# Spectral-layer kernel: a shorter statistics chain between layers, and eight chunk buffers in the transform half

### What is the reference?

```python
for l in range(LAYERS):
    sc = _spectral_conv(h, w1r[l] + 1j * w1i[l], w2r[l] + 1j * w2i[l])   # rfft2, 2 x 16 x 16 modes, irfft2
    pw = jnp.einsum('bihw,oi->bohw', h, pw_w[l]) + pw_b[l][None, :, None, None]
    y = sc + pw
    mean = y.mean(axis=(0, 2, 3), keepdims=True)
    var = y.var(axis=(0, 2, 3), keepdims=True)
    y = (y - mean) * jax.lax.rsqrt(var + EPS)
    y = y * gamma[l][None, :, None, None] + beta[l][None, :, None, None]
    h = jax.nn.gelu(y, approximate=False)
```

### What was edited?

The statistics of the first 56 chunks are aggregated ahead of the last quad, and those of the last 8 at the end; two weighted matmuls (7/8 and 1/8) join the two parts. The reciprocal root takes three steps of two instructions instead of four of three. A GELU on a small tile stands ahead of ScalarE's wait for scale and shift. The transform half gets four more buffers, `YF[4..7]`, in the second half of the mode weights' tile, so the load of a chunk waits for the transpose of the chunk eight before it. The first eight chunks of the next pass are loaded during the last four chunks of the inverse half. The pointwise weights and the first mode weights load when all transposes of the layer are done, instead of at the sixth quad. The head takes eight buffers in its first quad, four after that.

```diff
+        YF = [YC[:, i, :] for i in range(4)] + [WM[:, 1, i * CH:(i + 1) * CH] for i in range(4)]
...
+        def second(L, phase, q, k):
+            return phase == 0 and not first(L) and k >= 4 and not (head(L) and q > 0)
...
+        def forward_chunk(L, q, k):
+            return YF[k] if second(L, 0, q, k) else YC[:, k % 4, :]
...
+            def load_forward(q, k):
+                if k < 4:
+                    load(q, k)
+                else:
+                    eng.dma_start(YF[k], ydram[q * NK + k]).then_inc(s_fl[k - 4], 16)
+
+            def forward_passes(L):
+                with eng.Fori(0, NQ - 1) as q:
                     for k in range(NK):
+                        eng.wait_ge(s_xt, XT_CREDIT + L * 64 + q * NK + k + 1)
+                        load_forward(q + 1, k)
+
+            def inverse_passes(L, store):
...
+                for k in range(NK):
+                    eng.wait_ge(s_y, Y_CREDIT + L * 64 + (NQ - 1) * NK + k + 1)
+                    if k < 4:
+                        load(NQ - 1, k + 4)
+                    else:
+                        eng.nop().then_inc(s_pace, 1)
+                        eng.wait_ge(s_st[k % 4], ST_CREDIT + L * 16 * STORED + STORED)
+                        load_forward(0, k - 4)
+                        eng.wait_ge(s_st[k % 4], ST_CREDIT + L * 16 * STORED + 2 * STORED)
+                        load_forward(0, k)
+                    store(NQ - 1, k)
...
-                    next_pass(L)
-                    passes(s_xt, XT_CREDIT + L * 64, 1, between=weights)
+                    forward_passes(L)
+                    eng.wait_ge(s_xt, XT_CREDIT + L * 64 + 64)
+                    eng.nop().then_inc(s_pace, 1)
+                    weights()
...
+                pe.wait_ge(s_aw, 2)
                 pe.wait_ge(s_sm, L * SMALL + 1)
-                pe.matmul(psT[0][:, 0:1], AV[:, :], MV[:, 0:1], start=True, stop=True).then_inc(s_av, 1)
-                pe.wait_ge(s_sm, L * SMALL + 4)
-                pe.matmul(psT[0][:, 1:2], AV[:, :], MV[:, 4:5], start=True, stop=True).then_inc(s_av, 1)
+                pe.matmul(psT[0][:, 0:1], AV[:, 0, :], MV[:, 0:1], start=True, stop=False)
+                pe.wait_ge(s_sm, L * SMALL + 2)
+                pe.matmul(psT[0][:, 0:1], AV[:, 1, :], MV[:, 2:3], start=False, stop=True).then_inc(s_av, 1)
+                pe.wait_ge(s_sm, L * SMALL + 5)
+                pe.matmul(psT[1][:, 0:1], AV[:, 0, :], MV[:, 6:7], start=True, stop=False)
+                pe.matmul(psT[1][:, 0:1], AV[:, 1, :], MV[:, 7:8], start=False, stop=True).then_inc(s_av, 1)
...
                 if not first(L):
+                    act.activation(GS[:, :], FC1B[:, 0:1], ACT.Gelu)
                     act.wait_ge(s_ss, L)
...
+            def aggregate_bulk(L):
+                dve.wait_ge(s_bn, BN_CREDIT + L * 64 + 56)
+                dve.memset(MV[:, 15:16], 0.0)
+                dve.bn_aggr(MV[:, 0:2], BN[:, 0:BULK, :].rearrange("p n s -> p (n s)")).then_inc(s_sm, 1)
+                dve.wait_ge(s_sm, L * SMALL + 1)
...
-                step(dve.bn_aggr(MV[:, 0:2], BN[:, :, :].rearrange("p n s -> p (n s)")))
+                step(dve.bn_aggr(MV[:, 2:4], BN[:, BULK:, :].rearrange("p n s -> p (n s)")))
+                means, average = MV[:, 0:4].rearrange("p (g s) -> p g s", s=2)[:, :, 0], psT[0][:, 0:1]
                 dve.wait_ge(s_av, 2 * L + 1)
-                step(dve.tensor_copy(col(2), psT[0][:, 0:1]))
-                step(dve.tensor_tensor(col(3), col(0), col(2), ALU.subtract))
-                step(dve.scalar_tensor_tensor(out=col(4), in0=col(3), scalar=col(3), in1=col(1),
-                                              op0=ALU.mult, op1=ALU.add))
+                step(dve.tensor_tensor(MV[:, 4:6], means, average.broadcast_to((128, 2)), ALU.subtract))
+                for g in range(2):
+                    step(dve.scalar_tensor_tensor(out=col(6 + g), in0=col(4 + g), scalar=col(4 + g), in1=col(2 * g + 1),
+                                                  op0=ALU.mult, op1=ALU.add), wait=g == 1)
+                step(dve.tensor_scalar(col(8), average, -1.0, None, ALU.mult), wait=False)
...
-                for _ in range(4):
-                    step(dve.scalar_tensor_tensor(out=col(7), in0=col(6), scalar=-0.5, in1=col(6),
-                                                  op0=ALU.mult, op1=ALU.mult))
-                    step(dve.tensor_tensor(col(7), col(7), col(5), ALU.mult))
-                    step(dve.scalar_tensor_tensor(out=col(6), in0=col(7), scalar=1.5, in1=col(6),
-                                                  op0=ALU.add, op1=ALU.mult))
+                for _ in range(3):
+                    step(dve.tensor_scalar(t, y, y, x, ALU.mult, ALU.mult))
+                    step(dve.tensor_scalar(y, t, 1.5, y, ALU.subtract, ALU.mult))
...
+                aggregate_bulk(L)
                 inverse(L, 8, 0, prepare=False, following=False)
                 scale_shift(L)
```

More of the change, by code:

```diff
@@ L14 @@
 RSQRT_SEED = 0x5F3759DF
+HALF_SEED = RSQRT_SEED - (1 << 22)
 def first(L):
@@ L53, in build_tokenizer @@
         ID = sb("c_identity", [128, 128])
-        AV = sb("c_average", [128, 128])
+        AV = sb("c_average", [128, 2, 128])
         PW = sb("pointwise_w", [128, 128])
@@ L67, in build_tokenizer @@
         MV = sb("bn_small", [128, 16])
+        GS = sb("gelu_start", [128, 1])
         SS = sb("bn_scale_shift", [128, 2])
@@ L104, in build_tokenizer @@
         s_yl = [sem(f"chunk_loaded{i}") for i in range(4)]
+        s_pace = sem("sync_wait_passed")
+        s_fl = [sem(f"second_ring_loaded{i}") for i in range(4)]
         s_xl = [sem(f"image_quarter_loaded{i}") for i in range(4)]
@@ L153, in build_tokenizer @@
         s_av = sem("bn_average_done")
+        s_aw = sem("averages_weighted")
         s_ss = sem("scale_shift_ready")
@@ L169, in build_tokenizer, with head @@
         NCONST = 31
-        SMALL = 22
+        SMALL = 17
+        BULK = 7 * 16
         STORED = 48
+        def head(L):
+            return isinstance(L, int) and L == LAYERS
+        def second(L, phase, q, k):
+            return phase == 0 and not first(L) and k >= 4 and not (head(L) and q > 0)
         def loaded(L, phase, q, k):
-            return 16 * (L * 32 + (phase - 1) * 16 + q * 2 + k // 4 + 1)
+            if phase == 1:
+                return 16 * (L * 24 + q * 2 + k // 4 + 1)
+            if head(L):
+                return 16 * (L * 24 - 8 + (1 if q == 0 else q * 2 + k // 4))
+            return 16 * (L * 24 - 8 + q + 1)
+        def forward_chunk(L, q, k):
+            return YF[k] if second(L, 0, q, k) else YC[:, k % 4, :]
         def s2_bank(L, g):
@@ L201, in _ @@
             for dst, src in ((C1[:, :, :], t["c1"]), (C2[:, :, :], t["c2"]), (C3[:, :], t["c3"]),
-                             (C4[:, :], t["c4"]), (ID[:, :], t["ident"]), (AV[:, :], t["avg"]),
+                             (C4[:, :], t["c4"]), (ID[:, :], t["ident"]), (AV[:, 0, :], t["avg"]),
                              (FC0B[0:64, :], t["fc0_b"]), (FC0B[64:128, :], t["fc0_b"]),
@@ L232, in load @@
                 eng.dma_start(YC[:, k % 4, :], ydram[q * NK + k]).then_inc(s_yl[k % 4], 16)
[L234 to L240, removed]
-                    for k in range(NK):
-                        if not (last and k >= 4):
-                            eng.wait_ge(free, base + per * (q * NK + k + 1))
-                            load(q + (k + 4) // NK, (k + 4) % NK)
[L246 to L264, removed]
+            def load_forward(q, k):
[5 more added lines that the diff above has]
+                with eng.Fori(0, NQ - 1) as q:
+                    for k in range(NK):
+                        eng.wait_ge(s_xt, XT_CREDIT + L * 64 + q * NK + k + 1)
+                        load_forward(q + 1, k)
@@ new lines, in inverse_passes @@
+            def inverse_passes(L, store):
+                for k in range(4):
+                    load(0, k)
+                with eng.Fori(0, NQ - 1) as q:
+                    for k in range(NK):
+                        eng.wait_ge(s_y, Y_CREDIT + L * 64 + q * NK + k + 1)
+                        load(q + (k + 4) // NK, (k + 4) % NK)
+                        store(q, k)
+                for k in range(NK):
+                    eng.wait_ge(s_y, Y_CREDIT + L * 64 + (NQ - 1) * NK + k + 1)
[8 more added lines that the diff above has]
+                    store(NQ - 1, k)
@@ L266, in mode_weights, with head_passes @@
+            def head_passes(store):
+                for k in range(4):
+                    eng.wait_ge(s_f1, 2 * (k + 1))
+                    load(1, k)
+                store(0, NK - 1)
+                for q in range(1, NQ):
+                    for k in range(NK):
+                        if q < NQ - 1 or k < 4:
+                            eng.wait_ge(s_f1, 2 * (q * NK + k + 1))
+                            load(q + (k + 4) // NK, (k + 4) % NK)
+                        store(q, k)
             def mode_weights(L, c):
```

(75 more changed lines are left out.)

### What did one profiled run look like?

The page is one execution under the profiler, slowest core; times in us unless marked ns, Lnnn a source line. Parts: engine busy times, 40 slices in busy tenths (PEclk is TensorE's granted clock), DMA queues, the critical chain, the costliest instruction groups (busy, mean ns, idle before and its releaser), DMA issues. The chain is left out here.

```text
span 2721.5 us, 84100 instructions
## 1 busy us (share of the span) xinstructions
PE 2079.8 (76%) x33032; PEld 1332.1 (49%) x33058; DVE 1800.3 (66%) x3215; ACT 1753.5 (64%) x1969; POOL 260.1 (10%) x180
## 2 busy tenths in 40 slices
PE   2555779938779966788984787997888497888886
PEld 0233655515555533574542565553222366777775
DVE  4444458868658868847867865883000378999998
ACT  2333444446568866656885655887998246888886
POOL 0000000000000000000000000000000203544444
PEclk9788899969889987899996889998999598999999
DMA  5444469987459987666997746997453100000001
GB/s 184 151 150 149 180 231 364 358 279 262 155 217 325 362 308 254 237 236 219 355 362 244 256 146 224 359 356 261 142 164 118 33 2 1 0 0 0 0 0 23
DMA packets 198269, 521.71 MB, mean 192 GB/s; under 512 B 43548, under 2 KB 46684, under 8 KB 189916
## 3 DMA queue, kind: packets, MB, share of 16 engines
q1 hardware_dynamic: 187868, 485.63, 51.3%
q10 hardware_dynamic: 9216, 33.56, 3.2%
q0 software_dynamic: 1024, 0.27, 0.1%
HBM read 347.13 MB, written 172.23 MB: 191 GB/s over the span
## 5 line engine op out<-in xcount | busy, mean ns | idle before, releaser
L587 ACT ACTIVATE y_in<-y_in,bn_scale_shift 128x1024 f32<-128x1024 f32 x448 | 548.7, 1235 | 154.8 <-DMA y_in<-y_scratch 142.9
L756 DVE STREAM_TRANSPOSE arena<-y_in 128x1024 f32<-128x1024 f32 x256 | 305.8, 1223 | 203.4 <-ACT y_in L579 139.6
L389 PE MATMUL ps<-arena,c_w_forward 32*32 32x512 f32 x4096 | 210.7, 843 | 255.7 <-DVE mode_weights L763 132.9
L629 ACT ACTIVATE row_modes<-ps,layer_params 128x1024 f32<-128x1024 f32 x256 | 284.6, 1112 | 184.9 <-PE ps L481 148.4
L481 PEld LDWEIGHTS ps<-c_w_inverse,arena 64*128 64x128 f32 x4096 | 251.3, 189 | 209.1 <-issue 209.1
L475 PE MATMUL ps<-y_in,pointwise_w 64*64 64x512 f32 x2048 | 276.2, 608 | 41.0 <-DVE arena L799 19.5
L799 DVE STREAM_TRANSPOSE arena<-ps 128x512 f32<-128x512 f32 x256 | 250.5, 1051 | 81.2 <-PE ps L460 80.2
L481 PE MATMUL ps<-c_w_inverse,arena 64*128 64x128 f32 x4096 | 300.7, 287 | 0.0
L805 DVE BATCH_NORM_STATS2 bn_stats<-row_modes 128x512 f32 (+1 forms) x256 | 171.4, 670 | 118.8 <-ACT row_modes L629 117.1
L1121 POOL TENSOR_TENSOR tokens_normed<-tokens_normed,ffn_bias 128x768 f32<-128x768 f32 x120 | 219.0, 1825 | 232.7 <-DVE tokens_normed L1647 232.7
L1304 PE MATMUL pm<-w_ffn_centered,message_t 128*64 128x130 f32 x2880 | 188.7, 281 | 58.1 <-ACT message_t L1418 56.9
(11 more groups left out here) (186 smaller groups left out, 3336.5 us busy)
## 6 DMA issues: line engine op xcount, KB each, us to landing
y_in<-y_scratch SPq DMA_DIRECT2D x512, 512.0 KB, 5.3
mode_weights<-in_modew SPq DMA_DIRECT2D x64, 1024.0 KB, 7.3
y_scratch<-row_modes SPq DMA_DIRECT2D x256, 256.0 KB, 4.5
y_scratch<-row_modes SPq DMA_DIRECT2D x512, 128.0 KB, 4.6
y_scratch<-y_in ACTq DMA_DIRECT2D x64, 512.0 KB, 3.7
mode_weights<-x_parts SPq DMA_DIRECT2D x96, 72.0 KB
x_parts<-modes SPq DMA_DIRECT2D x12, 192.0 KB, 2.6
modes<-in_x SPq DMA_DIRECT2D x4, 384.0 KB, 4.8
```

The lines of the kernel that those rows point to most:

```text
L389: last = pe.matmul(ps1[cb][32 * j:32 * j + 32, :], C1[row, wh, :], xts[i][row, j * 32:j * 32 + 32, wh, n * 16:n * 16 + 16], start=(wh == 0 ...
L587: act.activation(YC[:, k % 4, :], YC[:, k % 4, :], ACT.Gelu, bias=SS[:, 1:2], scale=SS[:, 0:1]).then_inc(s_hc, 1)
L629: act.activation(YO[k % 4], psY[k % 2][:, :], ACT.Identity, bias=PRM[:, 2:3]).then_inc(s_ye, 1)
L756: dve.transpose(XT[i][:, k * CH:k * CH + CH], YC[:, k % 4, :]).then_inc(s_xt, 1)
```

### How long did it take before?

| | before |
|---|---|
| time, median of 3 runs | 2723.85 us (2721.59 to 2727.73) |
| profiled execution, its own time | 2723.19 us |
| its span | 2721.5 us |
| TensorE matmul busy | 2079.8 us (76%) |
| VectorE busy | 1800.3 us (66%) |
| ScalarE busy | 1753.5 us (64%) |
| chunk loads, `y_in` from `y_scratch` | 512, 512 KB each, 5.3 us to landing |
| GELU on a chunk, L587 | 448, mean 1235 ns; 142.9 us idle before it for the load |
| transpose of a chunk, L756 | 256, mean 1223 ns |

### What was predicted before the run?

VectorE, with transposes and turned sums in strict order, was taken to bound the transform half, so removed waits shorten it: 2723.85 - 16 (chain at four seams) - 45 (waits for GELU) = 2663 us, between 2644 and 2688.

### Faster or slower?

The kernel now needs 2.3% less time.

The changed kernel takes 2660.47 us (median of 4 runs, 2657.95 to 2666.52), against 2723.27 us before: a ratio of 0.9771, 95% interval 0.9759 to 0.9783. That is 62.8 us less, 2.3%. The profiled execution has a span of 2664.8 us; it is the slowest of the four, so its trace shows 56.7 us of the gain.

The account below looks back on a forecast made before the run.

Parts of the forecast that it names:

- waiting for chunk loads: Transform halves of layers 1 to 3: GELU stands for loads; eight buffers and loads four chunks earlier remove waits, 45 us.
- The chain: At four seams: most aggregation moves earlier, some eight steps fall away, one small product comes in; 4.1 us each, 16 us.
- 0.45 had been estimated: At each seam: aggregating only an eighth of the blocks at the end takes 0.45 us instead of 3.62 us.
- 0.9 had been forecast: Chain steps behind the aggregation: 1.3 us saved by dropped steps, less 0.4 us for one more small product.
- Eight dropped steps: In each seam's VectorE chain: some eight of twenty steps of 0.16 us fall away, saving 1.3 us.
- The transposes' wait for GELU: Layers 1 to 3: of 63.3 us, about 4 us of first GELUs must remain; three quarters of the other 59 go.
- the sum of 61 us: Whole kernel: 16 us from the chain at four seams plus 45 us from the transposes' waits for GELU.
- The late mode weights: After the transposes: mode weights load later, but products reading them start at 751.45, last transposes at 718.16, so hidden.
- The way to slower: Transform half: DMA rate sets waits, only 16 us go, prefetches and late weights cost time; near 2738 us, chance slower 0.03.

### Why was the prediction right?

The forecast was 2663 us, between 2644 and 2688; the kernel takes 2660.47 us, against 2723.27 us before. Its direction and its size held, and so did its main mechanism, waiting for chunk loads; what it said of why the loads came late, and of where the chain would gain, held in part.

**The main cause.** The transform half of layers 1 to 3 stood for chunk loads. They could start only when VectorE had freed one of four buffers, and once in each half they stood behind 2 MB of mode weights in the same queue. With the loads changed alone (four more buffers, eight chunks ahead, weights moved to the end) and the old statistics chain the kernel took 2678.15 us, 44.6 us less than before. In layer 1's transform half VectorE was idle for 15.9 of 127.2 us before, for 1.7 of 111.0 us after, and over the kernel ScalarE's GELU waited 37.5 us for loads instead of 142.9. By the traces the running halves of the three layers, 378.4 us before and 340.5 after, shortened by two causes of about the same size: moving the weights, with nothing else changed, took off 17.5 us, and the deeper ring on top of that 17.9 us (with four chunks loaded ahead of the seam in both kernels). These are single traces, in which some 7 us can be scatter. With the short chain and the moved weights but four buffers, and a pass's first loads issued behind all stores, the kernel took 2698.81 us, some 35 us over the full change (by the ratios to the kernel before). The four more chunks that are loaded ahead of the seam are some 11 us of this (2671.7 us without them).

**The chain, forecast at 4.1 us a seam, 16 us in all.** The chain itself came out near its size; what it gave did not. Into layer 1 the time from the last statistics to GELU fell by 5.07 us, of which 1.28 us is the table load. The Trainium skill's page "ScalarE: Activation LUTs" (section "What ACT_TABLE_LOAD costs") gives about 1283 ns for a table load; this trace agrees, 1.28 us. The early GELU on a small tile moved three of them into ScalarE's idle time. The chain itself gave 3.8 us: 3.04 us from the aggregation (3.62 to 0.58 us, where 0.45 had been estimated) and 0.74 us from the steps behind it, where 0.9 had been forecast. Eight dropped steps of 0.16 us were counted; six fell away (21 to 15), and some of the new ones are longer: the two instructions of a Newton step (one step of the reciprocal root) take 272 and 214 ns, so a Newton step from start to start costs 0.56 us against 0.58 us for three instructions before, and it was the dropped fourth step that saved.

The short chain alone took 2706.78 us, 16.0 us less than before, but this agreement with the forecast is in good part luck. In its trace the four seams gave 5.1, -0.2, 0.1 and 3.2 us, 8.3 together, and the rest came in other stages, where no run shows what the chain does. Into layers 2 and 3 the seam did not shorten at all (25.1 us from the last statistics to the first width transform, 24.9 and 25.2 before), because VectorE, whose loop branches back there, began its first transpose 6.3 to 6.7 us behind the chain instead of 3.3 to 3.4, and the late loads stood behind that. In the full change this takes 5.8 and 5.4 us, and what the seams into layers 2 and 3 gained, 4.0 and 4.9 us, came in good part from the fifth to eighth chunks, whose loads are there by then. The forecast added chain and loads as if they were independent, which the totals bear out (16.0 + 44.6 = 60.6, together 62.8) but the stages do not.

**The transposes' wait for GELU, 63.3 us, of which three quarters of 59 were counted as gone.** It fell by 37.3 us to 26.0, a little less than the 45 us. The missing part lies at two seams, where VectorE's first transpose came 5.82 and 5.35 us behind its chain, against 1.58 us into layer 1, where no branch lies between; the trace counts this as waiting for GELU. The stages together moved nearly as the sum of 61 us said: 19.6 us at the seams and the head, 37.9 us in the running halves.

**The late mode weights, taken as merely hidden.** This step of the forecast was incomplete: it looked for a cost of the move, and put its gain at nothing. They are hidden: the mode products start behind VectorE's copies before and after (3.8 us), not behind weights. But taking them out of the middle of the half was also a gain: that move alone brought 2709.11 us, 13.7 us less, because two loads of 1 MB stood ahead of the chunk loads in one queue and GELU had waited 6.5, 6.4 and 7.5 us behind them in the three layers. The total still came out, since the forecast took its 45 us from all waits for GELU, whichever held the loads up; that it gave them to the buffers alone does not fit the runs with four buffers, where the move was worth as much in the running halves as the deeper ring that came on top. How much of the move's gain is left with eight buffers, which might have covered that wait by themselves, wasn't tried: the four new buffers lie in the tile that these weights load into.

**The way to slower, that DMA rate and not depth sets the waits.** This didn't happen. In layer 1's half the DMA engines moved 242 GB/s before and 244 after, at a busy share of 0.72, and elsewhere in the trace of before they moved up to 364 GB/s, so it was not their rate that held the chunks up. At the same rate the shorter half moves fewer bytes: the 2 MB of weights now load behind it, and more chunks are there when it begins.

### What carries over to other kernels?

Where an engine works in strict order on chunks, compare its busy time with the length of the stage: here 111 us in 127 us said how much earlier loads could give, and 109 in 111 says that nothing more is to be had there by loading. A big transfer in the same queue as a shallow ring of smaller ones holds the ring up (here 2 MB cost GELU 6.4 to 7.5 us a layer with four buffers), so put it where the ring rests. And shortening a serial chain uncovers what it had hidden: check that the loads, and the engines' own branches, are ready by the new end of the chain.

### What did the runs show of the hardware?

**A loop branch on VectorE.** Into layer 1, which is entered without a branch back, the first transpose began 1.4 us after the first GELU had started in all seven kernels. Behind the loop's branch VectorE's idle time from the last small step to the first transpose into layers 2 and 3 goes with what the DMA engines do at that time:

| | into layer 2 | into layer 3 | DMA share, 3 us behind the chain |
|---|---|---|---|
| before | 3.29 us | 3.37 us | 0.46, 0.43 |
| late weights alone | 3.24 us | 3.32 us | 0.30, 0.27 |
| loads alone, old chain | 3.38 us | 3.99 us | 0.30, 0.31 |
| full change with four chunks ahead | 3.29 us | 3.68 us | 0.05, 0.06 |
| full change | 5.82 us | 5.35 us | 0.99, 1.00 |
| short chain and late weights, four buffers | 5.88 us | 6.70 us | 1.00, 0.91 |
| short chain alone | 6.34 us | 6.70 us | 0.90, 0.90 |

In the old kernel the long chain, the table load and GELU had covered most of it; in the full change some 4 us a seam are lost in two seams. The Trainium skill, "Runtime: NRT & Kernel Launch", section "Instruction fetch mechanics", says that a taken branch whose target isn't in the engine's small instruction window makes it fetch the target by DMA first. The traces agree with that: each of these fourteen gaps holds 16 KB packets of an instruction queue, and the gaps into layer 1 hold none. The page gives no length. All eight gaps with a DMA share of 0.46 or less are 3.2 to 4.0 us long, all six with 0.90 or more 5.3 to 6.7. That full DMA engines lengthen the fetch is the reading these rows suggest; no run changed the traffic and nothing else, so it is not shown.

**Small VectorE steps are not all alike.** With one value per partition, an operation with a constant took 153 to 159 ns, one with one per-partition scalar and a constant 214 ns, one with two per-partition scalars 272 ns. The aggregation took 582, 3182 and 3616 ns for 96, 672 and 768 values a partition, that is (3616 - 582) / 672 = 4.5 ns for each and some 150 ns beside.
